# An attention block on one core: maxima by fours, and the PSUM banks split four and three

## The diff under test

The banks of `scores_q` become four and a group takes four tiles; `shared` has three banks; and the positions in `PLAN` are other ones, for all the tasks. `MAX_AT`, the positions between which a half image's groups are spread, stays. In the prologue, groups for `scores_q` and groups of two in `shared` alternate, as before.

```diff
 BANKS_T = 2
-BANKS_Q = 3
-GROUP = 3
+BANKS_Q = 4
+GROUP = 4
 MAX_AT = ((60, 118), (0, 54))
-BANKS = 4
+BANKS = 3
...
 PLAN = {
-    (0, 1): ["PM1_0", "PM1_1"], (0, 3): ["ADD0_1", "PV0"], (1, 2): ["SUM3"], (1, 3): ["PV1", "DIV3"],
-    (2, 0): ["MEAN1_0"], (2, 1): ["PS1_0", "PV2", "SQ1_0"], (2, 2): ["MEAN1_1", "ADD0_2"],
...
-    (27, 1): ["ADD3_5"], (28, 0): ["PV26"], (28, 1): ["PV27"], (28, 2): ["PV28", "ADD3_6"], (29, 0): ["PV29"],
-    (29, 2): ["QK6"], (30, 0): ["PV30"], (30, 1): ["JOIN0", "NM0"], (31, 0): ["QK7"], (31, 1): ["PV31"],
+    (0, 0): ["PV0"], (0, 2): ["PM1_0", "PM1_1"], (1, 1): ["SUM3", "ADD0_1"],
+    (2, 1): ["MEAN1_0", "PS1_0", "PV1", "DIV3", "MEAN1_1", "PV2", "ADD0_2", "SQ1_0"],
...
+    (28, 3): ["ADD3_6", "QK6", "PV28"], (29, 0): ["JOIN0", "PV29"], (29, 3): ["PV30"], (30, 0): ["NM0"],
+    (30, 3): ["QK7"], (31, 0): ["PV31"],
 }
```

## What the kernel has to compute

```python
x_tok = jnp.transpose(x.reshape(B, C, H * W), (0, 2, 1))
res = layernorm(x_tok, norm_w, norm_b)
q = jnp.einsum('bsc,hcd->bshd', res, Q_W) + Q_b        # k and v alike
qk = jnp.einsum('bshd,bthd->bhst', q, k) * (1.0 / jnp.sqrt(C))
attn = jax.nn.softmax(qk, axis=-1)
o = jnp.einsum('bhst,bthd->bshd', attn, v)
o = jnp.einsum('bshd,hdc->bsc', o, O_W) + O_b + x_tok
m = layernorm(o, ln2_w, ln2_b)
m = gelu(m @ W1.T + b1, approximate=False) @ W2.T + b2
out = jnp.transpose(m + o, (0, 2, 1)).reshape(B, C, H, W)
```

## Where the time went without the edit

| | before |
|---|---|
| median of 3 runs | 2421.64 us (2421.6 to 2422.63) |
| the profiled execution: time, and span of its trace | 2427.52 us, 2425.5 us |
| busy: TensorE, VectorE, ScalarE, GpSimd | 92%, 70%, 64%, 76% |
| chain of waits: TensorE, VectorE, ScalarE | 75%, 18%, 3% |
| of it: `shared` matmuls, `pv` matmuls, `maxima` reductions, `scores_q` matmuls | 49%, 17%, 13%, 9% |
| TensorE busy in four stretches of 150 us from 500 to 1100 us | 141.8, 143.2, 140.3, 140.5 us |

### One profiled run, no edit

The page is one execution under the profiler, slowest core; times in us unless marked ns, Lnnn a source line. Parts: engine busy times, 40 slices in busy tenths (PEclk is TensorE's granted clock), DMA queues, the critical chain, the costliest instruction groups (busy, mean ns, idle before and its releaser), DMA issues.

```text
span 2425.5 us, 31801 instructions
## 1 busy us (share of the span) xinstructions
PE 2231.7 (92%) x11856; PEld 693.3 (29%) x11856; DVE 1700.7 (70%) x1460; ACT 1540.7 (64%) x2657; POOL 1854.6 (76%) x529
## 2 busy tenths in 40 slices
PE   5698999999999999999999999999999999999798
PEld 2222332323223232332323223232322323233122
DVE  6766777767677676767767677676767767676775
ACT  2366766757666666766756666675766666666464
POOL 2379978888787987888798797898888798788100
PEclk7799999999999999999999999999999999999889
DMA  3111112121111112111111201212111111201101
GB/s 86 27 44 40 30 37 61 27 62 44 50 30 35 53 44 61 36 44 44 36 53 44 60 24 41 61 27 62 44 48 32 35 53 44 62 17 42 30 8 45
DMA packets 65733, 104.58 MB, mean 43 GB/s; under 512 B 23856, under 2 KB 24624, under 8 KB 65584
## 3 DMA queue, kind: packets, MB, share of 16 engines
q1 hardware_dynamic: 65584, 102.57, 14.9%
HBM read 35.14 MB, written 16.78 MB: 21 GB/s over the span
## 4 chain that ended last, share of the span: by engine, by line
PE 75%; DVE 18%; ACT 3%; issue 3%; DMA 0%; POOL 0%; ACTq 0%; DVEq 0%
PE shared L713 49%; PE pv L713 17%; DVE maxima L589 13%; PE scores_q L713 9%; ACT expo L523 1%; DVE exp_sum L353 1%; DVE y L614 1%; DVE q_lo L581 1%; DVE x L574 1%; ACT shared L468 1%; ACT q_hi L495 0%; ACT shared L470 0%; DVE attended L609 0%; PE shared L748 0%; DMA x<-in_x_dram 0%
## 5 line engine op out<-in xcount | busy, mean ns | idle before, releaser
L589 DVE TENSOR_REDUCE maxima<-scores_q 128x3 f32<-128x1536 f32 x695 | 1187.2, 1708 | 386.5 <-PE scores_q L713 384.2
L523 ACT ACTIVATE expo<-shared 128x512 f32<-128x512 f32 x2048 | 1120.4, 598 | 490.1 <-PE shared L713 481.3
L353 POOL TENSOR_TENSOR exp_sum<-exp_sum,expo 128x2048 f32<-128x2048 f32 x300 | 1359.0, 4530 | 54.9 <-ACT expo L523 25.1
L713 PE MATMUL shared<-q_stack,k_stack 97*128 97x512 f16 x2048 | 694.8, 390 | 19.5 <-DVE y L614 12.0
L713 PE MATMUL pv<-expo,v_tok 128*32 128x512 f32 x4096 | 558.3, 620 | 2.8 <-DVE attended L609 1.7
L353 POOL TENSOR_TENSOR exp_sum<-expo 128x2048 f32<-128x2048 f32 x60 | 271.8, 4529 | 331.6 <-ACT expo L523 190.2
L713 PE MATMUL scores_q<-k_hi,q_hi 32*128 32x512 f16 x2023 | 278.2, 392 | 113.6 <-DVE maxima L589 106.4
L713 PEld LDWEIGHTS shared<-q_stack,k_stack 97*128 97x128 f16 x2048 | 169.7, 97 | 726.8 <-issue 388.2
L713 PEld LDWEIGHTS scores_q<-k_hi,q_hi 32*128 32x128 f16 x2023 | 73.6, 91 | 402.1 <-issue 395.1
L713 PE MATMUL shared<-pair_sum,mean_ones 128*128 128x512 f32 x256 | 150.9, 674 | 13.8 <-POOL pair_sum L339 13.5
L713 PEld LDWEIGHTS pv<-expo,v_tok 128*32 128x32 f32 x4096 | 85.3, 109 | 185.3 <-issue 114.1
(11 more groups left out here) (91 smaller groups left out, 1897.4 us busy)
## 6 DMA issues: line engine op xcount, KB each, us to landing
x<-in_x_dram SPq DMA_DIRECT2D x16, 1024.0 KB, 4.8
q_stack<-q_hi SPq DMA_DIRECT2D x256, 64.0 KB, 2.0
k_stack<-k_hi SPq DMA_DIRECT2D x256, 64.0 KB, 2.0
y<-in_x_dram SPq DMA_DIRECT2D x16, 1024.0 KB, 5.1
out_dram<-y SPq DMA_DIRECT2D x32, 512.0 KB, 2.8
k_stack<-k_lo SPq DMA_DIRECT2D x128, 64.0 KB, 2.0
q_stack<-q_lo SPq DMA_DIRECT2D x128, 64.0 KB, 2.0
expo<-in_L_conv_W_dram SPq DMA_DIRECT2D x2, 256.0 KB, 4.1
```

Of the source, the lines that this page charges most:

```text
L353: add(exp_sum[:], first, expo[:, t % RING], ALU.add).then_inc(tiles_added, 1)
L523: nc.scalar.activation(expo[:, s % RING, j, :], shared[:, bank_of[b, s, j], :], ACT.Exp, scale=SCALE).then_inc(exp_ready, 1)
L589: nc.vector.tensor_reduce(maxima[:, at:at + n], {"q": scores_q, "t": shared}[banks][:, 0:n, :], AX.X, ALU.max).then_inc(max_ready, 1)
L713: return nc.tensor.matmul(dst, lhs, rhs, start=start, stop=stop, skip_group_check=True)
```

## Expected

The prediction took TensorE, busy about 94%, to bound the kernel. From 2421.6 us it took 60 us of passes and 40 us of maxima's waits and added 35 us for shared banks: about 2355 us, range 2295 to 2430 us.

## Timing with the edit

The kernel now needs 0.71% more time.

The changed kernel takes 2439.9 us (median of 4 runs, 2439.5 to 2440.41) against 2421.62 us of before: 1.0071 times, with a 95% interval of 1.0055 to 1.0087. It is slower by 0.7%. Its profiled execution took 2440.41 us, with a span of 2438.4 us. (The profiled execution of before took 5.9 us more than the median of before, so the two traces differ by 12.9 us where the medians differ by 18.3.)

What follows compares the result with a forecast made beforehand.

Steps and rivals of the forecast that it cites:

- A fourth tile rides along nearly free: Maxima's score matmuls: tiles on different array rows run at once; next matmul starts 0.32 us after three, nearly unchanged with four.
- 186 groups fewer save 60 us of TensorE's time: After the prologue, 31 half images need 16 groups each in place of 22, at 0.32 us of TensorE per group.
- A reduction of four takes about 2295 ns: VectorE's maxima reduction, by a line through 684 ns for one tile and 1758 ns for three; little gain for VectorE.
- The waits for the maxima lose 40 us: TensorE's waits for the reduction emptying the maxima's banks, 106.4 us before: groups 33% further apart take 40 us off.
- 35 us for the turnover of three banks in place of four: Added cost at shared: exponentials' scores and products turn over three banks, and longer reductions delay products that VectorE empties.
- strongest way to the other side: Three shared banks stall TensorE at most products, about 120 us; only 60 us saved, maxima's waits stay; slower: 0.18.
- the 2480 us there: Whole-kernel time forecast if the shared banks' stalls cost about 120 us and only the 60 us of passes are saved.
- The sum itself: Whole kernel: 2421.6 - 60 (passes) - 40 (maxima's waits) + 35 (shared banks), about 2355 us.

## Review

### Why the prediction was wrong

The main cause of the measured outcome: what TensorE saved in an image came back to it as waits, at two places that hide each other, and either of them alone takes all but a few tenths of the saving. One is the turnover of three `shared` banks in place of four, at which TensorE waits 6.2 us an image, against 0.7 us before. The other is GpSimd's running sums of the exponentials, which the change does not touch; with the bank given back TensorE waits 6.2 us an image for them, against 1.5 us before. For each unit (four heads, half the queries, eight tiles of exponentials) GpSimd adds up seven tiles in six adds, and TensorE's SUM product waits for the last add.

Ten images from the steady part of each trace, in us. "Five adds" leaves one tile out of the sums, so that GpSimd has one add less in each unit. "Fourth bank" is the kernel after with four banks of `shared` again, paid for by leaving out every fourth tile of the maxima; that saves TensorE nothing by itself, as the matmul after a group starts 0.32 to 0.33 us after the group with three tiles as with four. Waits under 0.15 us are not in the table.

| kernel | ten images | TensorE busy | its granted clock | waits: maxima | at the SUM products | others at `shared` |
|---|---|---|---|---|---|---|
| before | 1443.0 | 1367.2 | 0.98 | 48.1 | 14.7 | 6.6 |
| before, five adds | 1409.4 | 1347.8 | 1.00 | 48.1 | 0 | 6.8 |
| after | 1435.5 | 1318.1 | 1.00 | 20.7 | 25.0 | 61.9 |
| after, five adds | 1404.8 | 1311.7 | 1.00 | 20.7 | 0 | 62.5 |
| after, fourth bank | 1442.3 | 1310.8 | 0.98 | 33.6 | 62.3 | 30.4 |
| after, fourth bank, five adds | 1357.3 | 1283.7 | 1.00 | 34.6 | 0 | 34.8 |

From before to after TensorE is busy 4.9 us an image less and waits 2.7 us less for the maxima. But the waits at `shared` other than those at the SUM products grow from 0.7 to 6.2 us an image, and those at the SUM products by 1.0 us; an image is 0.7 us shorter. Giving the fourth bank back halves the waits at `shared`, but then the SUM products wait 6.2 us an image and the granted clock is 0.98 again: an image takes 144.3 us, against 144.2 us before. With one add less on GpSimd those waits are gone in every kernel, but without the fourth bank the change still gives almost nothing (140.8 us an image before, 140.5 after). With both the image falls to 135.7 us, and the kernel to 2294.96 us, 0.9467 times before.

So with GpSimd out of the way the new positions and groups of four give 5.1 us an image (140.8 to 135.7), and the bank that they need takes 4.8 of it back. GpSimd's side is a ring: six adds of 4.53 us for each of four units, with its other work, keep it busy 122.5 us of an image, before and after, and between two units it waits for the SUM product on TensorE and for the first exponentials of the next, 19 to 20 us an image more. Together that is about 142 us, the image to within 2 us.

On top of an almost unchanged image stands the price of the prologue, the work ahead of the first image. There two of the `shared` banks serve the maxima, and the products were left with one bank in place of two; the first score tile for the exponentials came 11.4 us later. With two banks for them the kernel took 2429.84 us in place of 2439.9, so 10.1 of the 18.3 us are this. By the traces the first image (+4.8 us) and the end (+5.5 us) also lost, and the images between gained 8.8 us; neither end was tried by itself. The medians keep less of these 8.8 us, as the traced execution of before was 5.9 us above its median.

Point by point:

- A fourth tile rides along nearly free, and 186 groups fewer save 60 us of TensorE's time: right. Four tiles take the 0.32 us that three took. That TensorE's busy time fell by 65.7 us is in part its clock, 0.98 in the images before and 1.00 after; at 1.00 in both, with five adds, the table has 1347.8 and 1311.7 us, 3.6 us an image or 58 us in sixteen. The Trainium skill, "TensorE: Matmul & The Clock Gate", Part 3, "The mechanism", has tiles of different row groups overlap, with starts some 4 ns apart; the trace agrees, with 0.39 us for three and 0.40 us for four.
- A reduction of four takes about 2295 ns: right, 2292 ns. The waits for the maxima lose 40 us: right in size, 47.7 us.
- 35 us for the turnover of three banks in place of four: too small, and the first step that failed. In the steady images the waits at `shared`, without those at the SUM products, grew by 5.5 us an image, 88 us in sixteen; by the kernels with five adds the bank is worth 4.8 us an image, 77 us in sixteen. Over the whole span TensorE's idle time grew by 78.6 us although the waits for the maxima shrank, so the other waits grew by about 126 us. That is the size that the prediction gave to its strongest way to the other side (120 us); the 2480 us there came from the maxima's waits staying, which they did not.
- The sum itself, the second step that failed: it took each microsecond saved on TensorE, busy 94%, as one saved in the end, so that only its own terms could take the saving back. A right price for the bank would not have been enough: with the bank given back, the SUM products' waits for GpSimd took the saving (14.7 to 62.3 us in ten images). GpSimd, busy 85% in the same stretches, does not occur in the prediction. The Trainium skill, "GPSIMD Engine Reference", 3.1 "Elementwise — side-by-side cycle accounting", gives 4497 ns for an add of 2048 fp32 elements and 2293 ns for the same on VectorE; the traces agree, with 4530 ns on GpSimd and 2283 ns on VectorE, which makes the sums of the last image. By the traces such a ring of six adds cannot take less than 27 us a unit, 109 us an image.
- The prologue was put at nothing in the sum, although the diff changes how many banks its products have: it cost 10.1 us.
- The new positions have no term either. They are not neutral: with the old positions and the new banks the kernel took 2593.78 us, with the new positions and the old banks 2608.64 us.

The table also says how a lighter GpSimd reaches TensorE. In the kernel before, the image got 3.4 us shorter with five adds: 1.5 us are the waits at the SUM products, and 1.9 us the same matmuls run at a granted clock of 1.00 in place of 0.98. In the kernel after, at 1.00 either way, 2.5 of the 3.1 us are those waits. What stays open is why the granted clock fell in the images of before and of the fourth bank and hardly in the others, and why TensorE's busy time differs by 2.8 us an image between the last row and the fourth at the same clock; neither was tried by itself.

### What to carry to other kernels

Before a saving on the busiest engine is booked, add up every other engine's busy time in one image together with the hand-overs of its ring: here GpSimd's 122 us and 20 us of hand-over were as long as the image, and TensorE's 94% hid it. Two holds of like size hide each other: with the bank given back alone the kernel after took 0.6% less time, with the lighter GpSimd alone 2.1%, with both 5.9%. A busy time on TensorE is to be compared at the same granted clock. And where a constant splits a resource between stages, look at the stage that runs once: one bank in place of two for the prologue's products cost 10 us.

### What the runs showed of the hardware that was not expected

The wait that carried half of the cause had no name of its own: TensorE's starts 0.1 us after the end of a GpSimd add were put down to nothing ("issue") in one kernel and to ScalarE in another. Setting the start of the waiting instruction against the end of GpSimd's add told what the label did not, and adding up the waits of the SUM products, whatever their label, gave the whole of it: 14.1 of the 39.4 us put down to the exponentials in the kernel after were waits for GpSimd.

TensorE's granted clock was not 1.00 throughout an image that kept it busy 94%. In the kernel before it fell to the lower of its two levels (1.2 GHz in place of 2.4) for short stretches in each image. One began 0.2 us after TensorE had waited 1.41 us for the maxima (the wait; then the 10 us up to the fall, and 3 us from it on, with the granted clock behind the engines' busy times):

```profile
823.38 0.41 PE L713 MATMUL scores_q<-k_hi,q_hi 32*128 32x512 f16 x3 [1.41 <-DVE maxima L589]
```

```profile
813.60:823.60 10.00, 8.44 (x43) 2.43 (x42) 8.54 (x9) 6.84 (x11) 10.00 (x4) 1.00 0.25 60
823.60:826.60 3.00, 3.00 (x13) 0.70 (x10) 1.76 (x1) 0.00 (x0) 3.00 (x2) 0.50 0.00 0
```

With five adds the same waits of 1.41 us stood in the trace, and over ten images the granted clock was 1.00; so this wait alone does not settle it.
